# Channel attention plus a 7x7 depthwise layer on eight cores: norms from squares, shared rows copied by GpSimd, one matmul for the pixel scale

### What does this kernel compute?

```python
# x: (4, 384, 128, 128) float32
# layer 0
x_norm = layernorm_over_channels(groupnorm(x)) * ln1_w + ln1_b
q = dwconv3x3(conv1x1(x_norm, wq), dwq)      # and k, v in the same way
q = q / maximum(norm(q, over all pixels), 1e-12)          # per channel
k = k / maximum(norm(k, over all pixels), 1e-12)
attn = softmax(einsum('bndl,bnel->bnde', q, k) * scale)   # 8 heads of 48 channels, l = 16384 pixels
x = x + layernorm_over_channels(einsum('bnde,bnel->bndl', attn, v)) * ln2_w + ln2_b
# layer 1
x = x + depthwise7x7(groupnorm(x), kernel gated by mean and max of x)
```

### What was edited?

Three things change, all around the main loop.

- Norms: all six q and k chunks are squared by ScalarE with an accumulated sum (6 squares a block in place of 4, at new places in its list). The 8 matmuls of q with itself leave every Gram row, and with them their diagonal sums behind the loop.
- Shared rows: the copy of the last two rows of each of nine chunks to the top of `ubuf` moves from ScalarE to GpSimd, between its adds. ScalarE waits for the copy ahead of the second half of a chunk, as before.
- Pixel scale: ScalarE writes the root in four pieces of 32 partitions into the diagonal blocks of a zeroed [128, 4, 128] tile, and one matmul of 512 columns per half spreads it, in place of four of 128 columns.

```diff
-SQUARED = (1, 3, 4, 5)
-OWN = tuple(d // 2 for d in range(0, ND, 2) if d not in SQUARED)
+SQUARED = tuple(range(ND))
-SQUARE_AT = {3: 0, 8: 1, 13: 2, 17: 3}
+SQUARE_AT = {2: 0, 5: 1, 8: 2, 11: 3, 14: 4, 17: 5}
+HALO_AT = {(0, 1): 2, (0, 3): 3, (0, 6): 4, (0, 8): 5, (1, 3): 6, (1, 6): 7, (1, 8): 8}
+NEXT_HALO_AT = {(2, 5): 0, (2, 7): 1}
...
             for z in range(1, PRODS):
                 e = c * PRODS + z
                 pool.wait_ge(prod_ready, prod_count(n, e))
...
                 nc.gpsimd.tensor_tensor(acc, acc if z > 1 else part(e - 1), part(e), ALU.add).then_inc(pool_step, 1)
-                if z in between:
-                    between[z]()
+                if (c, z) in HALO_AT and n > 0:
+                    halo(n, HALO_AT[(c, z)])
+                if (c, z) in NEXT_HALO_AT and n < NB - 1:
+                    halo(n + 1, NEXT_HALO_AT[(c, z)])
+                if (c, z) == VARIANCE_AT and n < NB - 1:
+                    variance(n + 1)
+
+        def halo(n, p):
+            m = ORDER[p]
+            if m in DVE_CHUNKS:
+                pool.wait_ge(chunk_done, chunk_count(n - 1, DVE_CHUNKS.index(m)))
+            else:
+                pool.wait_ge(prod_ready, prod_count(n - 1, (POOL_CHUNKS.index(m) + 1) * PRODS - 1))
+            nc.gpsimd.tensor_copy(ubuf[:, m, 0:2, 1:W + 1], ubuf[:, m, RB:RB + 2, 1:W + 1]).then_inc(halo_ready, 1)
...
         def root(n):
             act.wait_ge(rvar_ready, n + 1)
-            A(rstd, rvar, ACT.Sqrt, bias=zero1[:, 0:1]).then_inc(rstd_ready, 1)
+            for r in range(ROWS_T):
+                rows = slice(QUAD * r, QUAD * (r + 1))
+                ins = A(rstd_diag[rows, r], rvar[rows], ACT.Sqrt, bias=zero1[rows, 0:1])
+            ins.then_inc(rstd_ready, 1)
...
                 if j == 0 and i != 0:
                     chunk_used(n - 1, m)
-                    act.wait_ge(u_evicted, n * U_TILES + (t + HALVES + 2) - U_TILES)
-                    A(ubuf[:, m, 0:2, 1:W + 1], ubuf[:, m, RB:RB + 2, 1:W + 1], ACT.Copy).then_inc(halo_ready, 1)
                 if j == HALVES - 1 and i != 0:
                     act.wait_ge(halo_ready, n * M9 + (p + 1) - M9)
...
         def spread(n, j):
             pe.wait_ge(rstd_ready, n + 1)
-            for r in range(ROWS_T):
-                ins = mm(ps[:, 6, W * r:W * (r + 1)], from_row[:, ROWS_T * j + r, :], rstd, start=True, stop=True)
-            ins.then_inc(bc_ready, 1)
+            mm(ps[:, 6, :], half_row[:, j], rstd_diag.rearrange("p r w -> p (r w)"), start=True, stop=True).then_inc(bc_ready, 1)
...
         def gram_row(qT, start, stop):
...
-            for e, a in enumerate(OWN):
-                for c in range(P * a, P * (a + 1), QUAD):
-                    ins = mm(ps[c % P:c % P + QUAD, 7, GRAM_QQ + QUAD * e:GRAM_QQ + QUAD * (e + 1)], q[:, c:c + QUAD],
-                             q[:, c:c + QUAD], start=False, stop=stop, skip_group_check=True)
             ins.then_inc(gram_done, 1)
```

More of the change, by code:

```diff
@@ L80 @@
 assert PAIR % QUAD == 0 and PAIR <= P
-GRAM_QK, GRAM_QQ = 0, G * PAIR
-assert GRAM_QQ + len(OWN) * QUAD <= 512
+GRAM_QK = 0
 V_SLOTS, X_SLOTS, O_SLOTS, O_BANKS = 3, 4, 3, 5
@@ L140, in build @@
 def build(nc, x, w_qkv, dw_qkv, chans, w_avg, w_max, w_mix_ch,
-          ident_in, member_in, headmask_in, to_row_in, from_row_in,
+          ident_in, member_in, headmask_in, to_row_in, from_row_in, half_row_in,
           betam_in, wmk_in, delta_in, spread_in, out):
@@ L177, in build @@
         var = sb("var", [P, W])
-        diag32 = sb("diag32", [P, QUAD])
-        own = sb("own", [P, len(OWN), QUAD])
         sq_norms = sb("sq_norms", [P, len(SQUARED), NB + 1])
@@ L189, in build @@
         rvar = std2[:, 0]
-        rstd = rstd2[:, 0]
         to_row = sb("to_row", [P, RB // ROWS_T, QUAD])
@@ L230, in build @@
         prod, o = carve(o, PROD_SLOTS, PX)
-        o += PX
+        rstd_diag, o = carve(o, ROWS_T, W)
+        half_row, o = carve(o, HALVES, P)
+        o += PX - ROWS_T * W - HALVES * P
         o_end_acc = o
@@ L480, in _ @@
             tables = ((wraw, w_qkv), (ch, chans), (ident, ident_in), (member, member_in), (dw, dw_qkv), (hmask, headmask_in),
-                      (to_row, to_row_in), (from_row, from_row_in))
+                      (to_row, to_row_in), (from_row, from_row_in), (half_row, half_row_in))
             for b in range(GN_SLOTS, GN_BLOCKS):
@@ L628, in _ @@
             nc.gpsimd.memset(ubuf, 0.0).then_inc(const_set, 1)
+            nc.gpsimd.memset(rstd_diag, 0.0).then_inc(const_set, 1)
             def variance(n):
@@ L632, in variance, with chunk @@
                 nc.gpsimd.tensor_tensor(var[:], sqm[:], mu2[:], ALU.subtract).then_inc(var_ready, 1)
-            def chunk(n, c, between={}):
+            def chunk(n, c):
                 m = POOL_CHUNKS[c]
@@ L652, in chunk @@
                     nc.gpsimd.tensor_tensor(acc, acc if z > 1 else part(e - 1), part(e), ALU.add).then_inc(pool_step, 1)
-                    if z in between:
-                        between[z]()
+                    if (c, z) in HALO_AT and n > 0:
[11 more added lines that the diff above has]
+                nc.gpsimd.tensor_copy(ubuf[:, m, 0:2, 1:W + 1], ubuf[:, m, RB:RB + 2, 1:W + 1]).then_inc(halo_ready, 1)
             variance(0)
             for i in range(NB):
-                more = i != NB - 1
                 for c in range(len(POOL_CHUNKS)):
[L660 to L663, removed]
+                    chunk(i, c)
             for T in range(T2):
@@ L689, in _ @@
             act.sem_inc(u_evicted, 2)
-            act.wait_ge(const_set, 5)
+            act.wait_ge(const_set, 6)
             def group_root(step):
@@ L694, in group_root @@
                 A(gn_r[:], gn_tmp[:], ACT.Sqrt, bias=eps_gn[:, 0:1]).then_inc(gstd_ready, 1)
-            A(rstd[:, 0:1], zero1[:], ACT.Sqrt, bias=zero1[:, 0:1])
+            A(rstd2[:, 0, 0:1], zero1[:], ACT.Sqrt, bias=zero1[:, 0:1])
             group_root(1)
@@ L982, in _ @@
             mm = pe.matmul
-            pe.wait_ge(const_set, 5)
+            pe.wait_ge(const_set, 6)
             pe.wait_ge(wraw_scaled, 1)
@@ L1337, in _ @@
             moments(range(2 * GN_BLOCKS // 3, GN_BLOCKS))
-            dve.wait_ge(par_in, 16 * 6)
-            V.tensor_reduce(diag32[:], ident[:].rearrange("p (t j) -> p j t", j=QUAD), AX.X, ALU.add)
+            dve.wait_ge(par_in, 16 * 7)
             dve.wait_ge(gn_used, GN_BLOCKS)
@@ L1443, in _ @@
             for e, d in enumerate(SQUARED):
-                V.tensor_reduce(norm[:, d % 2, d // 2:d // 2 + 1], sq_norms[:, e], AX.X, ALU.add)
+                ins = V.tensor_reduce(norm[:, d % 2, d // 2:d // 2 + 1], sq_norms[:, e], AX.X, ALU.add)
+            ins.then_inc(nsum_ready, 1)
             dve.wait_ge(gram_done, H + 2)
[L1446 to L1450, removed]
             dve.wait_ge(nroot_ready, 1)
@@ L1643 @@
 _IN = ["x", "w_qkv", "dw_qkv", "chans", "w_avg", "w_max", "w_mix_ch",
-       "ident", "member", "headmask", "to_row", "from_row", "betam", "wmk", "delta", "spread"]
+       "ident", "member", "headmask", "to_row", "from_row", "half_row", "betam", "wmk", "delta", "spread"]
 def kernel(**inputs):
@@ L1659 @@
     heads, pairs = (split(c // n) for n in (HEAD, PAIR))
+    half_row = p[:, None] % QUAD == (QUAD // HALVES * np.arange(HALVES))[None, :]
     spread, delta = np.zeros((P, OUT_Y, P)), np.zeros((P, STEPS))
@@ L1670 @@
         "to_row": np.broadcast_to(np.repeat(np.eye(RB // ROWS_T), QUAD * ROWS_T // RB, axis=1) / C, (P, RB // ROWS_T, QUAD)),
-        "from_row": np.broadcast_to(row_of[:, :, None], (P, RB, P)), "spread": spread, "delta": delta,
+        "from_row": np.broadcast_to(row_of[:, :, None], (P, RB, P)),
+        "half_row": np.broadcast_to(half_row[:, :, None], (P, HALVES, P)), "spread": spread, "delta": delta,
     }
```

### Where does the old version spend its time?

How to read it: one execution, slowest core, us unless ns; L and a number is a source line. 1 busy time by engine, 2 the same in 40 slices (tenths; PEclk the granted TensorE clock), 3 DMA queues, 4 the chain that set the end, 5 groups by cost and what they waited for, 6 DMA issues and landing times.

```text
span 1823.2 us, 35077 instructions; the slowest of 8 cores (1788.0 to 1823.2 us)
## 1 busy us (share of the span) xinstructions
PE 1495.0 (82%) x14225; PEld 822.1 (45%) x14225; DVE 1472.1 (81%) x1507; ACT 1337.2 (73%) x1882; POOL 1147.5 (63%) x533
## 2 busy tenths in 40 slices
PE   0279999989899999898899999998588888576655
PEld 0244445445445544454455444544455555342222
DVE  5839978798897898898978978989559988957664
ACT  0037968789798797797897977979578987645552
POOL 2017967678797797787877967979147776703221
PEclk9569878899999999999999999999799998868887
DMA  9921110101102101112011011000499999679996
GB/s 305 328 59 38 40 58 24 47 31 52 59 24 59 47 24 59 41 42 59 24 59 47 36 47 49 34 24 24 118 235 256 265 257 239 164 145 230 230 230 146
DMA packets 159685, 194.03 MB, mean 106 GB/s; under 512 B 9628, under 2 KB 117260, under 8 KB 156196
## 3 DMA queue, kind: packets, MB, share of 16 engines
q1 hardware_dynamic: 156644, 186.98, 38.9%
q0 software_dynamic: 2880, 4.80, 0.9%
HBM read 140.62 MB, written 51.12 MB: 105 GB/s over the span
## 4 chain that ended last, share of the span: by engine, by line
DVE 31%; ACT 21%; PE 21%; DMA 9%; issue 9%; SPq 4%; POOL 4%; ACTq 0%; POOLq 0%; DVEq 0%
DVE ps L1388 14%; PE ps L1037 11%; ACT arena L755 8%; DMA arena<-in_x 5%; POOL arena L652 3%; ACT arena L730 3%; DVE arena L1368 3%; SPq L549 2%; PE ps L1296 2%; DMA arena<-x_scratch 2%; ACT arena L779 2%; DVE arena L1503 2%; DVE arena L1499 2%; ACT ps L740 2%; DVE arena L1487 2%
## 5 line engine op out<-in xcount | busy, mean ns | idle before, releaser
L652 POOL TENSOR_TENSOR arena<-arena 128x1024 f32<-128x1024 f32 (+1 forms) x384 | 901.8, 2352 | 257.4 <-ACT arena L755 215.1
L1388 DVE SCALAR_TENSOR_TENSOR ps<-arena,dw,ps 128x1024 f32<-128x1024 f32 (+1 forms) x672 | 821.1, 1274 | 164.7 <-ACT ps L740 161.1
L1037 PE MATMUL ps<-arena 128*128 128x512 f32 x1728 | 838.5, 628 | 0.7 <-ACT arena L730 0.5
L1037 PEld LDWEIGHTS ps<-arena 128*128 128x128 f32 x1728 | 325.5, 200 | 335.8 <-issue 327.6
L755 ACT ACTIVATE arena<-arena,dw 128x1024 f32<-128x1024 f32 (+1 forms) x432 | 473.7, 1143 | 0.9 <-POOL arena L652 0.9
L730 ACT ACTIVATE arena<-ps,bias_u 128x512 f32<-128x512 f32 x288 | 197.0, 684 | 153.2 <-PE ps L1037 152.7
L1296 PE MATMUL ps<-arena 128*26 128x128 f32 (+1 forms) x1536 | 124.4, 484 | 58.9 <-ACT arena L950 57.2
L441 POOL DMA_DIRECT2D out<-arena x60 | 40.1, 677 | 186.0 <-DVE arena L1637 186.0
L1049 PEld LDWEIGHTS ps<-ident,arena 128*128 128x128 f32 x762 | 93.6, 144 | 138.3 <-issue 64.0
L1049 PE MATMUL ps<-ident,arena 128*128 128x128 f32 x762 | 120.3, 283 | 30.1 <-DVE arena L1368 19.3
L673 POOL TENSOR_TENSOR arena<-arena 128x1024 f32<-128x1024 f32 x32 | 78.1, 2441 | 99.0 <-ACT arena L884 70.9
(11 more groups left out here) (169 smaller groups left out, 1580.5 us busy)
## 6 DMA issues: line engine op xcount, KB each, us to landing
arena<-x_scratch SPq DMA_DIRECT2D x170, 192.0 KB, 6.6
arena<-in_x SPq DMA_DIRECT2D x24, 1024.0 KB, 11.3
arena<-in_x SPq DMA_DIRECT2D x16, 1536.0 KB, 9.5
arena<-in_x SPq DMA_DIRECT2D x32, 768.0 KB, 7.9
arena<-v_scratch SPq DMA_DIRECT2D x32, 768.0 KB, 8.0
v_scratch<-arena SPq DMA_DIRECT2D x45, 512.0 KB, 2.9
x_scratch<-arena SPq DMA_DIRECT2D x32, 256.0 KB, 4.3
out<-arena SPq DMA_DIRECT2D x68, 78.0 KB
```

Source lines behind the costliest of these rows:

```text
L652: nc.gpsimd.tensor_tensor(acc, acc if z > 1 else part(e - 1), part(e), ALU.add).then_inc(pool_step, 1)
L1037: ins = mm(ps[:, 4 + t % 2, :], wc[:, k, P * m:P * (m + 1)], xin[:, odd, k, TILE * j:TILE * (j + 1)], start=(k == 0), stop=(k == G - 1))
L1388: V.scalar_tensor_tensor(out=dst if last else acc, in0=ubuf[:, m, r0 + dy:r1 + dy, dx:dx + W], scalar=dw[:, m, 3 * dy + dx:3 * dy + dx + 1 ...
```

### How fast was the old version?

| | |
|---|---|
| median of 3 runs | 1824.29 us (1821.22 to 1824.31) |
| profiled execution, own time | 1825.09 us |
| its span, slowest core | 1823.2 us |
| PE / DVE / ACT / POOL busy in the span | 82% / 81% / 73% / 63% |
| main loop 400 to 600 us: PE / DVE / ACT / POOL busy | 186.70 / 171.74 / 173.48 / 155.52 us of 200 |
| granted TensorE clock there | 0.98 |
| chain of waits, whole span | DVE 31%, ACT 21%, PE 21%, DMA 9%, issue 9%, POOL 4% |

### Did it help?

Run time went up by 4.4%.

The changed kernel took 1904.24 us (median of 4 runs, 1900.47 to 1906.09), the kernel before 1822.76 us beside it: 1.0445 times as long, 95% interval 1.0424 to 1.0466. That is 81 us more, where the forecast was 8.

The account below looks back on a forecast made before the run. Taken as bound by a cycle through all engines, some 72 us a block: -0.6 -1.2 +0.6 +2.0 = +0.8 us, 12 us over 15 blocks, less 4 us behind the loop, gives +8 us: 1832 us, range 1798 to 1850.

Parts of the forecast that it names:

- wait at tile 1: ScalarE, evicting tile 1, would stand for GpSimd's copy of chunk 0 behind the add of product 23: +2.0 us a block.
- copy ahead of the variance: On GpSimd, one row copy stands just ahead of the variance: 0.6 us a block on the path.
- ScalarE's leg up to the variance: On ScalarE, six copies go (2.5 us) and one square comes (some 1.3 us): 1.2 us a block less.
- shorter Gram behind `normalise`: On TensorE, two of eight Gram rows between `normalise` and the next block's first tile get shorter: 0.6 us a block less.
- The cycle: The main loop is bound by a cycle through all engines, some 72 us a block; no engine alone sets it.
- The root in pieces: On ScalarE, three more pieces of root counted only in its total, which "hardly changes"; no term of their own.
- The copies on GpSimd: GpSimd's nine copies at 0.5 to 0.7 us each, some 5 us a block, less than its idle time.
- Behind the loop: After the main loop, 13 Gram rows each shorter by 0.3 us give back 4 us.

### Why was the prediction wrong?

The kernel got 4.45% slower (81 us). "Slower" was right and the 8 us were not: a block of the main loop grew by 6.1 us (72.4 to 78.5), not by 0.8. The main cause is ScalarE work at places where other engines stand right behind it, together with what it did to TensorE's clock. The root in four pieces, two more squares and a wait for GpSimd's copy put off ScalarE's list, and TensorE's standing time moved ahead of work on the path, which then ran at the low clock: 2.6 us a block, the largest single term and one that the sum did not have. Below, a leg is the time between two events of a block: the variance on GpSimd, the two parts of `normalise` on VectorE, the last centre tap on ScalarE. A turn is the transposing of four pieces of q and k results on TensorE.

| us a block | forecast | measured |
|---|---|---|
| wait at tile 1 for GpSimd's copy | +2.0 | +1.8 |
| copy ahead of the variance | +0.6 | +0.4 |
| ScalarE's leg up to the variance: squares in, copies out | -1.2 | +0.6 |
| root in four pieces, ahead of the fifth centre tap | nothing | +0.8 |
| shorter Gram behind `normalise` | -0.6 | -0.2 |
| low clock behind `normalise` | nothing | +2.6 |
| block | +0.8 | +6.1 |

The measured terms add up to 6.0.

- **The cycle.** The prediction said that a cycle through all engines sets the loop, not one engine's sum. Right: in both kernels, once the loop is in its rhythm, the blocks repeat to 0.1 us nearly throughout, and TensorE's saved matmuls bought 0.2 us of it.
- **The wait at tile 1, forecast at 2.0 us.** Right: ScalarE stood 1.79 us for the copy of the first chunk, which GpSimd makes behind the add of product 23. With the first two copies moved behind earlier adds, the leg from the last centre tap to the variance fell from 44.2 to 42.3 us.
- **ScalarE's leg up to the variance, forecast at 1.2 us less.** This step failed. It took the copy at its duration, 0.41 us, for six copies. From start to next start a copy cost 0.31 us, and five stand in the leg: 1.5 us. One square more costs 1.13. Another 0.97 us is ScalarE standing for TensorE, 0.17 at tile 4 and 0.80 at tile 5. With the norms alone put back the leg fell by 2.1 us, and these two waits with it. By the order of the lists this is the place of the first square, tile 2, ahead of the eviction that frees PSUM bank 6 for TensorE, which stood 2.55 us there; the place alone was not tried.
- **The root in pieces, taken as part of a total that "hardly changes".** This step failed too. Four pieces of 32 partitions took 1.63 us from start to next start where one of 128 took 0.29. The 1.3 us stand ahead of the fifth centre tap, for which VectorE then waits (0.8 us between the two parts of `normalise`), and ahead of the first spread, which starts 9.7 us behind the variance, 8.1 before. With root and spread undone a block took 75.1 us in place of 78.5; with the four pieces kept and only the old matmuls put back it took 78.5 again. So the pieces cost 3.4 us, 0.8 by themselves and 2.6 by the clock, and the form of the matmul nothing.
- **TensorE's leg behind `normalise`, forecast at 0.6 us less.** This is where the sum was furthest off: the leg became 2.4 us longer (10.9 to 13.3). As the first spread came later, TensorE's standing time split: 2.24 us ahead of the second spread, and 3.85 ahead of the turn behind `normalise`. Before, it stood 3.75 us at the first place, and the clock fell for a spread and a tile that VectorE's taps hid; after, it fell for turn, Gram and tile 17, which are on the path (granted clock 0.60 of full in these 7 us, a mix of the two levels, 1.2 and 2.4 GHz; tile 17 took 4.49 us, 2.84 before). Twelve matmuls of no use in that gap brought the leg from 13.3 to 11.0 us. The Trainium skill, "TensorE: Matmul & The Clock Gate", Part 1, says that the default state is throttled and that activity releases the throttle; by that rule, work of no use ahead of the turn makes the rest faster, and the run with the twelve matmuls agrees. The saved Gram matmuls were worth 0.2 us of the 0.6: where this leg ran at full clock it took 10.7 us with the short Gram and 10.9 with the long one. From 10.7 to 13.3 are the 2.6 us of low clock.
- **The copies on GpSimd, estimated at 0.5 to 0.7 us.** They took 0.40. The Trainium skill, "GPSIMD Engine Reference", section 4.1, has GpSimd's one-input operations at about line rate and its two-input ones some two times slower than VectorE's; the rows agree as far as they go, 2.37 us for GpSimd's add of 1024 columns beside 1.27 for VectorE's tap of 1024, and 0.40 for a copy of 256 columns. The copies as such are neutral: with all nine back on ScalarE a block took 78.5 us too, as ScalarE then held up the fifth centre tap (8.3 us between the parts of `normalise`).
- **Behind the loop, forecast at 4 us less.** From the last centre tap to the first exponential of the softmax the slowest core took 40.0 us before and 39.4 after, 0.6 less. Two more squares of the last block and two more tail squares on ScalarE stand there against the shorter Gram; what each is worth was not measured.

The parts do not add up one by one. With only the first two copies earlier, or only the root and spread undone, or only the norms undone, a block takes 75.1 us in the mean each time, 3.4 less: 10.2 of 6.1 in all. Each gives back its own term (1.9, 0.8 and 2.1 us) and all or part of the low clock besides: behind `normalise` the leg fell to 10.7 us in every block with the root undone, and with the earlier copies or the old norms to 10.7 to 10.9 us in every third block and 12.3 to 12.5 in the others. So no part can be called the dearest by its single undoing. What is settled is the cost of each leg and that the clock makes 2.6 us of it; why a shorter leg elsewhere in the block spares part of the clock's fall stays open.

### What carries over to other kernels?

Where every engine is busy for 78 to 93% of the loop and each waits for the others once a block, an engine's total does not give the time; write down, for each instruction that is added, which eviction, spread or centre tap stands behind it in the same list, and who waits for that one. Splitting a small operation by partitions multiplied its cost here, 0.29 us to 1.63. When the work of a block shifts by a microsecond or two, look where TensorE stands still in the new order, and what runs next: idle time ahead of work that another engine hides cost nothing here, and ahead of work on the path it made a tile of 2.84 us take 4.49.

### What did the runs show of the hardware that was not expected?

- Small ScalarE operations overlap: a 128x256 copy shows 0.41 us and costs 0.31 from start to next start; one root of 128x128 shows 0.40 and costs 0.29. The 32x128 pieces of the root show 0.39, no less for a quarter of the partitions, and did not overlap: they start 0.40 to 0.42 us apart.
- The same standing time of TensorE has different outcomes: after 2.14 us of it the next gram ran in 0.70 us in one block and in 1.19 us in the next, in a steady pattern of three blocks. After the 2.25 us ahead of the second spread, that spread and tile 16 ran at full clock in every block of the changed kernel's rhythm (1.13 and 2.74 us), and in many blocks with the added matmuls they did not (1.97 and 3.63). After 3.4 to 3.85 us the low clock followed in every block read, at times only behind the next one or two groups of matmuls.
- A filler that lifts the clock at one place can move its fall to another: the leg from the last centre tap to the variance rose from 44.2 to 45.9 us in more than half of the blocks (a block took 77.1 us in the mean, 76.2 in the best ones), so of the 2.3 us that the filler gave back behind `normalise` 0.9 were lost again.
